# Early-fusion block on one core: the text's fetch behind the weights, the last chunks of the tied output in another order, and its mixture in 64x32 tiles

**Trace summary.** How to read it: one execution, slowest core, us unless ns; L and a number is a source line. 1 busy time by engine, 2 the same in 40 slices (tenths; PEclk the granted TensorE clock), 3 DMA queues, 4 the chain that set the end, 5 groups by cost and what they waited for, 6 DMA issues and landing times. The chain is left out here.

```text
span 1420.1 us, 58410 instructions
## 1 busy us (share of the span) xinstructions
PE 1315.2 (93%) x22799; PEld 1150.4 (81%) x22799; DVE 1099.1 (77%) x2401; ACT 1028.9 (72%) x5728; POOL 806.0 (57%) x766
## 2 busy tenths in 40 slices
PE   3799999999999999999999888889899999969998
PEld 2699999999999999999999877889577878755565
DVE  2889899989999999989898867745468777764554
ACT  6799999989898989898988345554455555645554
POOL 3488888888888888888887725220820010122221
PEclk9999999999999999999999999999899999989999
DMA  8222222222222222222220050040200000013444
GB/s 262 99 87 92 88 91 91 92 92 91 91 92 91 92 92 91 92 92 92 90 100 3 1 120 3 3 180 4 61 32 4 33 33 33 33 41 72 96 90 89
DMA packets 84116, 107.48 MB, mean 76 GB/s; under 512 B 70738, under 2 KB 73682, under 8 KB 74706
## 3 DMA queue, kind: packets, MB, share of 16 engines
q1 hardware_dynamic: 81506, 99.76, 22.3%
q10 hardware_dynamic: 2352, 4.19, 1.0%
HBM read 87.17 MB, written 18.87 MB: 75 GB/s over the span
## 5 line engine op out<-in xcount | busy, mean ns | idle before, releaser
L515 ACT ACTIVATE x_bank<-x_bank 128x64 f32<-128x64 f32 x2016 | 414.1, 265 | 44.8 <-PE x_bank L649 44.7
L515 ACT ACTIVATION_READ_ACCUMULATOR x_bank<-x_bank 128x1 f32 x2016 | 392.6, 215 | 0.0
L442 POOL TENSOR_TENSOR wv<-wv 128x1024 f32<-128x1024 f32 x189 | 275.5, 1458 | 21.6 <-DVE wv L918 11.7
L699 PE MATMUL v_bank<-w_v,pixel 128*128 128x128 f32 x1496 | 214.8, 287 | 2.9
L686 PE MATMUL k_bank<-w_k,pixel 128*128 128x128 f32 x1536 | 210.3, 285 | 3.5 <-DVE kq L870 3.5
L686 PEld LDWEIGHTS k_bank<-w_k,pixel 128*128 128x128 f32 x1536 | 193.0, 197 | 7.3 <-DVE kq L870 4.1
L699 PEld LDWEIGHTS v_bank<-w_v,pixel 128*128 128x128 f32 x1496 | 191.6, 197 | 9.0 <-DVE wv L918 7.3
L918 DVE TENSOR_TENSOR wv<-v_bank,weight 128x512 f32<-128x512 f32 x251 | 170.0, 677 | 32.5 <-PE v_bank L699 26.8
L870 DVE TENSOR_TENSOR kq<-k_bank,q 128x512 f32<-128x512 f32 x256 | 174.4, 681 | 2.0 <-PE k_bank L686 1.8
L428 POOL TENSOR_TENSOR f<-pixel 128x1024 f32<-128x1024 f32 x48 | 113.5, 2364 | 80.4 <-ACT pixel L504 80.4
L878 DVE TENSOR_REDUCE l_bank<-kq 128x128 f32<-128x1024 f32 x128 | 155.9, 1218 | 0.0
(11 more groups left out here) (228 smaller groups left out, 2724.9 us busy)
## 6 DMA issues: line engine op xcount, KB each, us to landing
zT<-in_x SPq DMA_DIRECT2D x62, 1024.0 KB, 5.1
tokens_buffer<-h_scratch SPq DMA_DIRECT2D x1, 6144.0 KB, 18.4
h_scratch<-tokens_buffer SPq DMA_DIRECT2D x6, 1024.0 KB, 4.2
res<-h_scratch SPq DMA_DIRECT2D x32, 192.0 KB, 2.6
out<-final SPq DMA_DIRECT2D x32, 192.0 KB, 2.4
h_scratch<-tokens_buffer SPq DMA_DIRECT2D x2, 2048.0 KB, 15.9
zT<-in_x ACTq DMA_DIRECT2D x2, 1024.0 KB, 6.4
h_scratch<-in_txt SPq DMA_DIRECT2D x1, 2048.0 KB, 10.6
```

Source lines behind the costliest of these rows:

```text
L442: pool.tensor_tensor(s[:, 0:m], s[:, 0:m], s[:, m:2 * m], ALU.add).then_inc(agg_part, 1)
L515: last = act.activation(bank[:, n], bank[:, n], ACT.Square, accum_out=squares[slot % 2][:, group, img:img + 1])
L699: last = pe.matmul(bank[:, j, :], patches(slot, half, i, j), k.w_v[:], start=True, stop=True)
```

**Old kernel.**

| | before |
|---|---|
| median time, us | 1422.02 (1420.6 to 1422.8) |
| profiled execution, us | 1421.81 |
| its span, us | 1420.1 |
| mean granted TensorE clock | 0.986 |
| PE busy | 1315.2 us, 93% |
| PE weight load busy | 1150.4 us, 81% |
| VectorE busy | 1099.1 us, 77% |
| ScalarE busy | 1028.9 us, 72% |
| GpSimd busy | 806.0 us, 57% |

**Task.**

```python
# x [64, 64, 64, 64] (image, channel, row, column), txt [64, 128, 64]
h = tok(x)                                   # 4x4 patches -> 256 tokens of 64 channels per image
h = concatenate([h, txt], axis=1)            # [64, 384, 64]
h = h + attn(layernorm(h))                   # tied attention, below
h = h + ffn(layernorm(h))                    # 64 -> 128 -> two expert layers -> 64, one expert per image

# tied attention: one 64 x 64 attention matrix per head, summed over all 384 positions l
mn = layernorm(m) * gamma + beta             # m [N=64, L=384, 64]
q, k, v = mn @ Wq, mn @ Wk, mn @ Wv          # 8 heads of 32
g = sigmoid(mn @ Wg + bg)
att = softmax(einsum('slhc,tlhc->sth', q, k) * scale, axis=1)
o = einsum('sth,tlhc->slhc', att, v) * g     # the mixture by position l
out = o.reshape(N, L, 256) @ Wo + bo
```

**Change tried.** The text is fetched by SyncE's queue behind all weights of the setup, and no longer by ScalarE's queue behind the first image loads. The tied output takes the two halves of the sequence apart: values lie with half a in partitions 64a to 64a+63, each attention matrix is held as 64 columns without zeros in both partition halves, and the mixture takes 128 matmuls of 64 rows by 32 columns with 64 moving columns per chunk, where it took 64 of 128 rows by 32 columns with 128 moving columns. The value projection takes 32 matmuls of 64 stationary columns per chunk in place of 16 of 128. The gates are written in the order in which VectorE reads them. The build of the zero-padded attention blocks becomes one copy. After the last projection the rest of the pipeline is written out by hand: four rooms for chunks 20 to 23, PSUM banks that have come free for their turning, one chain of square roots for all four, and the splits shared by GpSimd and VectorE.

```diff
                 load_half(sp, x, k, 1, 1, 1)
                 setup.load_split(sp)
                 setup.load_others(sp)
+                sp.dma_start(k.h_tok[:, :, 2, :], w["txt"].rearrange("b t c -> t b c")).then_inc(text_loaded, 16)
                 sp.dma_start(k.gamma_row[:], w["attn_gamma"].partition_broadcast(P)).then_inc(affine_loaded, 16)
                 sp.dma_start(k.beta_row[:], w["attn_beta"].partition_broadcast(P)).then_inc(affine_loaded, 16)
                 over_pairs(body)
@@ -490,7 +490,6 @@
             def _(act):
                 load_half(act, x, k, 0, 0, 0)
                 load_half(act, x, k, 0, 0, 1)
-                act.dma_start(k.h_tok[:, :, 2, :], w["txt"].rearrange("b t c -> t b c")).then_inc(text_loaded, 16)
...
-        att2 = t.sb("att2", [P, 4, 64, 2])
+        att2 = t.sb("att2", [P, 4, 2, 64])
...
-        t_bank = [b[:].rearrange("p s k h c -> p (s k h c)") for b in bank]
+        t_bank = bank[0][:].rearrange("p s k h c -> p s (k h c)")
...
                 for g in range(4):
-                    pe.transpose(t_bank[g][:, 0:P], att2[:, g].rearrange("p t a -> p (t a)"), k.ident[:]).then_inc(att_turned, 1)
+                    last = pe.transpose(t_bank[:, g], att2[:, g].rearrange("p a t -> p (a t)"), k.ident[:])
+                last.then_inc(att_turned, 1)
 
             @block.scalar
             def _(act):
@@ -1322,15 +1322,10 @@
                 dve.reciprocal(inv[:], denom[:]).then_inc(vec, 1)
                 dve.wait_ge(vec, 5)
                 for a in range(2):
-                    last = dve.tensor_tensor(att2[:, :, :, a], score[:], spread(inv[:], 2, 64), ALU.mult)
+                    last = dve.tensor_tensor(att2[:, :, a, :], score[:], spread(inv[:], 2, 64), ALU.mult)
                 last.then_inc(vec, 1)
-                for g in range(4):
-                    dve.wait_ge(att_turned, g + 1)
-                    for h in range(2):
-                        last = dve.tensor_tensor(k.att_blocks[:, 2 * g + h].rearrange("p (s a) -> p s a", a=2),
-                                                 spread(t_bank[g][:, 64 * h:64 * h + 64], 2, 2),
-                                                 spread(k.parity[:], 1, 64), ALU.mult)
-                    last.then_inc(att_used, 1)
+                dve.wait_ge(att_turned, 1)
+                dve.tensor_copy(k.att_rows[:].rearrange("p (g h) s -> p g (h s)", h=2), t_bank[:]).then_inc(att_used, 1)
 
 
 
@@ -1340,20 +1335,20 @@
 
...
-        gate = [t.sb(f"gate{i}", [P, 2, P, CH]) for i in range(2)]
+        gate = [t.sb(f"gate{i}", [P, UNITS, CH, 64]) for i in range(2)]
...
-        o_bank = [t.ps(f"o_bank{i}", [P, CH // 2, P]) for i in range(UNITS)]
+        o_bank = [t.ps(f"o_bank{i}", [P, CH, 64]) for i in range(UNITS)]
...
+        late_r_bank = g_bank[:].rearrange("p t l -> p (t l)").rearrange("p (l c) -> p l c", c=64)
+        late_z_bank = dict(zip(range(19, CHUNKS), [b[:].rearrange("p a b -> p (a b)").bitcast(F16).rearrange("p (l t) -> p l t", t=P)
+                                                   for b in (o_bank[2], o_bank[3], v_bank, o_bank[0], o_bank[1])]))
...
+                def centre(m):
+                    pool.wait_ge(measured, 4 * m + 4)
+                    mean = k.stats[:, 4 * m:4 * m + 4, :, 1].rearrange("p g m -> p (g m)")
+                    pool.tensor_tensor(normed[room(m)][:], h_half[:, m * CH:m * CH + CH, :], spread(mean, 2, 64),
+                                       ALU.subtract).then_inc(late_centred, 1)
+                for m in range(19):
+                    second_part(m)
+                centre(20)
+                centre(21)
+                second_part(19)
+                pool.wait_ge(split_ready, 19)
+                centre(22)
+                second_part(20)
+                second_part(22)
...
-                            last = pe.matmul(v_bank[:, i], zcols[:, n * CH + 2 * a + i, :], k.w_vg[:, part, 0:256],
-                                             start=(part == 0), stop=(part == 1))
+                            for side in range(2):
+                                last = pe.matmul(v_bank[64 * side:64 * side + 64, i], z_sides[:, side, :, n * CH + 2 * a + i],
+                                                 k.w_vg[:, part, 0:256], start=(part == 0), stop=(part == 1))
                     last.then_inc(v_mm, 1)
 
                 def project_gates(n, q):
@@ -1425,29 +1442,35 @@
                     wait(pe, gate_ready, 4 * n + q)
                     for part in range(2):
                         last = pe.matmul(g_bank[:], k.w_vg[:, part, 256 + P * half:256 + P * half + P],
-                                         z_tokens[:, 64 * side:64 * side + 64, n * CH:n * CH + CH],
+                                         z_sides[:, side, :, n * CH:n * CH + CH],
                                          start=(part == 0), stop=(part == 1))
                     last.then_inc(g_mm, 1)
 
-                def mix(n, par, unit):
-                    half, first = unit // 2, unit % 2 * (CH // 2)
+                def mix(n, par, half):
                     pe.wait_ge(v_ready, 4 * n + 4)
-                    wait(pe, gated_ready, UNITS * (n - 1) + unit + 1)
-                    for i in range(CH // 2):
+                    wait(pe, gated_ready, UNITS * (n - 1) + 2 * half + 2)
+                    for i in range(CH):
                         for h in range(4):
                             head = 4 * half + h
-                            last = pe.matmul(o_bank[unit][32 * h:32 * h + 32, i], v[par][:, first + i, 32 * head:32 * head + 32],
-                                             k.att_blocks[:, head], start=True, stop=True)
+                            for side in range(2):
+                                rows = slice(64 * side, 64 * side + 64)
+                                last = pe.matmul(o_bank[2 * half + side][32 * h:32 * h + 32, i], v[par][rows, i, 32 * head:32 * head + 32],
+                                                 k.att_rows[rows, head], start=True, stop=True)
                     last.then_inc(mixed, 1)
 
                 def output(n, par):
 
                     pe.wait_ge(gated_ready, UNITS * n + UNITS)
-                    wait(pe, added, n)
+                    bank = r_bank
+                    if n == CHUNKS - 1:
+                        pe.wait_ge(gate_ready, 4 * CHUNKS)
+                        bank = late_r_bank
+                    else:
+                        wait(pe, added, n)
                     for i in range(CH):
                         for half in range(2):
                             for side in (slice(0, 64), slice(64, 128)):
-                                last = pe.matmul(r_bank[side, i], gatedT[par][:, half, i, side], k.attn_wo[:, half],
+                                last = pe.matmul(bank[side, i], gatedT[par][:, half, i, side], k.attn_wo[:, half],
                                                  start=(half == 0), stop=(half == 1))
                     last.then_inc(out_mm, 1)
...
+                for half in range(2):
+                    mix(23, 1, half)
+                output(22, 0)
+                output(23, 1)
+                turn_normed(18, 0)
+                pe.wait_ge(split_ready, 20)
+                turn_late(19)
+                pe.wait_ge(split_ready, 21)
+                turn_late(20)
+                pe.wait_ge(late_split, 1)
+                turn_late(21)
+                pe.wait_ge(split_ready, 22)
+                turn_late(22)
+                pe.wait_ge(late_split, 2)
+                turn_late(23)
...
-                    act.activation(gate[par][:, half, 64 * side:64 * side + 64], g_bank[:], ACT.Sigmoid, bias=k.bg_col[:, half:half + 1],
+                    act.activation(gate[par][:, q], g_bank[:].rearrange("p s i -> p i s"), ACT.Sigmoid, bias=k.bg_col[:, half:half + 1],
...
+                move_normed(17)
+                first_part(19)
+                move_normed(18)
+                move_late(19)
+                for m in range(20, CHUNKS):
+                    first_part(m)
+                move_late(20)
+                move_late(21)
+                move_late(23)
...
-                    half, first = unit // 2, unit % 2 * (CH // 2)
-                    dve.wait_ge(gate_ready, 4 * n + 2 * half + 2)
+                    half, side = unit // 2, unit % 2
+                    dve.wait_ge(gate_ready, 4 * n + unit + 1)
                     wait(dve, out_mm, n - 1)
-                    dve.wait_ge(mixed, UNITS * n + unit + 1)
-                    dve.tensor_tensor(gatedT[par][:, half, first:first + CH // 2], o_bank[unit][:],
-                                      gate[par][:, half].rearrange("p t i -> p i t")[:, first:first + CH // 2], ALU.mult).then_inc(gated_ready, 1)
+                    dve.wait_ge(mixed, 2 * n + half + 1)
+                    dve.tensor_tensor(gatedT[par][:, half].rearrange("p i (s a) -> p a i s", a=2)[:, side], o_bank[unit][:], gate[par][:, unit],
```

(133 more changed lines are left out.)

6 lines of the change are left out of this document (2 added, 4 removed).

**Effect.** The edit cost 1.1% of the run time.

The changed kernel takes 1438.32 us (median of 4 runs, 1434.4 to 1441.1) where the kernel before takes 1422.41 us in the same comparison: 1.011 times as long, 95% interval 1.008 to 1.014. The prediction was 1384 us.

The account below looks back on a forecast made before the run. The prediction took TensorE to bound the tied output and summed 1422 - 24 (mixture) - 7 (end) - 1 (attention blocks) - 6 (start) = 1384 us. Its range was 1366 to 1418 us with 8 chances in 10.

Parts of the forecast that it names:

- 1 in the attention blocks: Build of the attention blocks: one copy was to save 1 us.
- a shorter mixture is a shorter chunk: Tied output: TensorE has hardly a gap, so each half's saving of 0.5 us was to count 48 times.
- The term of 24 us saved: Mixture of the tied output: 48 halves, each 0.5 us shorter, were to take 24 us off.
- strongest objection: Mixture: records can't issue faster than 17.5 ns, a half takes 2.24 us, total 1435 us; slower had chance 0.12.
- The price of the mixture itself: Mixture of the tied output: about 11 ns a record, 1.4 us a half instead of 1.9.
- its two parts: Each mixture record: some 7 ns of streaming plus a remainder of about 4 ns.
- The values: Value matmuls of the tied output: streaming kept in pairs of column tiles, so counted as unchanged.
- 9.4: Tied output: a chunk of 9.4 us, for which ScalarE and VectorE were said to have slack enough.
- The start: Setup: with the text behind them, weights come 7 us earlier, of which about 6 us reach the steady state.
- The end: Last projection to first feed-forward matmul: the order by hand needs about 19 us instead of 26, 7 us gone.

**Why the prediction was wrong.**

The forecast was 1384 us, from 24 us saved in the mixture of the tied output (0.5 us in each of its 48 halves), 7 at the end of the tied output, 1 in the attention blocks and 6 at the start; the change took 1438.3 us, 16 more than before.

**The main cause.** The changed mixture asks for more instructions than TensorE is supplied with. It raises the matmuls of a chunk from 224 to 368 and the instructions, with the weight loads, from 448 to 736. They arrive in pages of 256, one packet of the instruction queue each, and a page that is worked off in less than 3.3 to 4.2 us (the spacings that restarts had, both ends in a run of the kernel before with each mixture matmul taken as two) ends in a gap before the next one. In the tied output of the changed kernel PE stood 33 us in 36 such gaps, 128 matmuls or a multiple of it apart, and a chunk took 11.6 us (mean of ten) where it took 10.4. The account closes: from the last record before each gap to the first one behind it the 36 gaps take 42 us (the one before 1167.35 takes 1.01 us, of which 0.80 counts as idle), the shorter mixture gives back 48 x 0.47 = 23 us and the longer values take 12, and 42 - 23 + 12 = 31. Measured are 32, the difference to the run with the old mixture put back. The runs show that it is the number of instructions: with the old mixture and only each of its matmuls taken as two, so no new tile and no column more, the kernel took 1457.5 us with the same gaps; with the new tiles in f16, 240 matmuls per chunk, it took 1359.1 us and the gaps were gone; with those same f16 matmuls split in two, 368 per chunk, it took 1444.3 us and the gaps were back, 40 us in 37 of them. With the old form of the mixture put back alone it took 1406.2 us, so the new one turns a gain of 16 us into a loss of 16.

The Trainium skill, page "Runtime: NRT & Kernel Launch", section "Instruction fetch mechanics", says that an engine's instructions are refilled in blocks of 16 KiB, 256 instructions, and that crossing a block's border is mostly hidden. With the block the trace agrees: 16 KB per packet, and gaps that lie 128 matmul and weight load pairs apart. With the second it agrees only where a page lasts long enough, as in the kernel before, with a packet per 6.0 us; at one per 4.0 us the measurements decide, and the crossing costs up to 1.9 us in the changed kernel.

**The step that failed: a shorter mixture is a shorter chunk.** The term of 24 us saved came out as 32 us lost. The argument priced the mixture by what a record takes, and tested ScalarE and VectorE for slack, but put the supply of instructions at nothing, where the change asks for 64% more of them in a stage in which TensorE had hardly a gap. Its strongest objection named an issue floor of 17.5 ns per record, giving 1435 us. That time is close to the measured one by luck, as the mechanism is another: in an undisturbed half the 128 records took 1.41 us, 11.0 ns each, well below that floor.

**The price of the mixture itself was right, its two parts are not shown.** 1.4 us per half was forecast and 1.41 measured, where it was 1.88 (the start of the mixture to that of the values behind it). The forecast was about 7 ns of streaming and about 4 ns on top for each record. In f16 a record of 64 columns takes 9.6 ns (0.61 us over 64) and one of 32 columns 8.7 (1.12 us over 128), so there half the columns save under 1 ns, and by these two the part that does not depend on the columns is about 8 ns, an estimate. That 7 and 4 add up to the right price for fp32 is then in part luck. The Trainium skill, page "TensorE: Matmul & The Clock Gate", section "Part 3: Packing small matmuls", gives about 4 ns of issue per tile on top of the streaming; the trace agrees for fp32, with 11.0 - 7, and not for the f16 tiles, where the measurements decide.

**The values were mis-sized.** Said to be unchanged, a group of values takes 0.65 us to the start of its gates (1168.38 to 1169.03) with eight matmuls of 64 stationary columns, where four of 128 took 0.52 before:

```profile
1169.72 0.68 PE L1419 MATMUL value_bank<-w_vg,zT 128*128 128x256 f16 x4
1170.24 0.59 PE L1427 MATMUL gate_bank<-zT,w_vg 128*128 128x512 f16 x2
```

Over 96 groups that is 12 us, half of what the mixture saves. Even with instructions in supply, the chunk would take 10.4 - 2 x 0.47 + 4 x 0.12, or 9.9 us, and not 9.4. The f16 run confirms this sum: its half takes 0.61 us, so 9.9 - 2 x 0.8 gives 8.3 us, and 8.3 was measured.

**The start was right, and its larger gain is in part a disturbance in the profile before.** The wait of VectorE for the last small weight fell from 16.1 to 10.0 us, 6 us as forecast. Its wait for the attention weights, 4.5 us before they were taken up at 31.79 us, went too; with the text behind them they were taken up at 23.52 us. Its first product with keys came at 37.4 us in place of 46.9. The tied output began 9.5 us earlier with the old mixture and 10.5 with the new one, of which 0.6 is the shorter build of the attention blocks, forecast as 1. But 3.1 us of this lie in two instructions of VectorE, here before and then in the kernel before with each mixture matmul taken as two, whose program is the same up to there:

```profile
35.93 2.26 DVE L238 CAST wi_hi<-wv 128x128 f16<-128x128 f32 x1
38.22 1.37 DVE L239 TENSOR_TENSOR wi_lo<-wv,wi_hi 128x128 f16<-128x128 f32 x1
```

```profile
35.15 0.23 DVE L238 CAST wi_hi<-wv 128x128 f16<-128x128 f32 x1
35.41 0.29 DVE L239 TENSOR_TENSOR wi_lo<-wv,wi_hi 128x128 f16<-128x128 f32 x1
```

That kernel reached the tied output at 996.7 us and not at 1000.1, and against it the gain is 6.1 us with the old mixture and 7.1 with the new one. The slow pair coincides with an instruction of GpSimd that starts at 35.74 us and takes 2.37 us; that the one causes the other, and in how many executions it happens, is not shown.

**The end was right in direction and too large.** From the last gates to feed-forward 7 us less were forecast; with the old mixture it was 4.0 us less. What holds it is one chain of square roots and scaling for four chunks, in which PE waits 7.0 us for GpSimd's split. In the full change two of the gaps, of 1.7 and 1.1 us, fall into this end as well. Feed-forward, which the change leaves as it is, took 1.2 us less with the old mixture and 2.4 with the new one. That goes with the clock: before, it was granted at 0.50, its lower level, in the first 6.1 us of feed-forward, with the old mixture put back at 0.51 in the first 3.9 us, and in the changed kernel at 1.00.

**What to carry to other kernels.**

Where TensorE is the engine that bounds a stage, count its instructions beside its columns: 128 matmuls with their weight loads are a page here, and in these kernels a page had to hold 3.3 to 4.2 us of work. This form with smaller tiles, no zeros and half the streaming lost because it doubled the matmuls of the mixture in an already dense stage; a type that needs one record in place of two got the gain (1359 us in f16, with the low bits left out). And look at the page that is densest, not at the average: a page with much work does not pay for one with little.

**What the runs showed of the hardware that was not expected.**

- In the changed kernel packets of the instruction queue start 1.1 to 1.9 us after each restart, take 0.9 to 1.5 us, and PE goes on 1.2 to 1.6 us after the end of the packet before its restart. It reads as if the page that follows were asked for only when PE goes on with the one before; what sets these parts wasn't tried. The longest gaps are packets that start late: for the gap of 2.29 us in the kernel with the split old mixture the packet started at 1163.75 us, 7.1 us after the one before it, and why is open.
- "issue" in the waits is not always harmless. At the border of two blocks of work the kernel before shows idle PEld of 0.42 us by that name, which costs PE nothing; in the middle of a block of equal matmuls here it was a gap in supply.
- Gaps can be followed by a lower clock: after a gap of 2.29 us 128 records took 2.95 us in place of 1.99, at a granted clock of about 0.6, and the split f16 run, with 40 us of gaps, was granted 0.92 from 1100 to 1180 us. The changed kernel, with gaps of up to 1.9 us, kept 1.00 from 1000 to 1260 us.
- At the start the changed kernel was granted a clock of 0.50, the lower of its two levels, between 20 and 40 us, where the kernel before had 1.00, and still its tied output began 10.5 us earlier: in that stretch TensorE isn't what bounds.
